# A row-scale kernel on one Trainium2 core: dot products and bias sums a tile ahead of the final products, and a new order of the last transfers

## Chip, core, metric

The kernel runs on one core of one Trainium2 chip. The metric is device time in microseconds (us). The kernel before takes 943.84 us (median of three runs, 943.83 to 944.17).

## What is computed

```python
# initial, X: 16384 x 2048 float32; alphas: 2048 x 1; bias: 2048
scale = X @ alphas
return initial * scale + X + bias
```

Each row of X gives one number, its dot product with `alphas`. The row of `initial` is multiplied by that number, and X and the bias are added. 268 MB are read and 134 MB are written; nothing is read twice.

## The kernel before

The 16384 rows are cut into 64 tiles (numbered 0 to 63 here) of 256 rows. A tile puts two neighbouring rows on each of the 128 partitions, so that a tile of X, of `initial` or of the output is 2048 KB (2.097 MB), 16 KB on a partition. There are four slots for X (`x_tiles`) and four for `initial` (`init_tiles`); tile n uses slot n mod 4. The output is written over the tile of `initial` and stored from there.

Four instruction streams are written by hand, and semaphores alone order them:

- SyncE (SP) issues the loads, in the order X0, initial 0, X1, initial 1, and so on. From tile 4 on (`load_again`, lines 85 to 94) it waits for `mixes_done` of tile n-4 before it issues X n (line 91), and for `stored` of tile n-4 before it issues `initial` n (line 94). X of tile 63 is issued at line 107, and `initial` of tile 63 comes in four pieces of 512 KB (half a row for each partition, line 111), each with a semaphore of its own. SP works through this list in order, so a wait holds back everything behind it.
- TensorE spreads `alphas` and the bias over all partitions once, at the start, into PSUM (lines 122 and 127), from two rows of 8 KB that ScalarE's queue loads.
- VectorE (DVE) does for each tile two dots (line 135, 128 x 2048 with a sum into `scales`), two shifts (line 142, X plus bias in place) and two mixes (line 151, `initial` times scale plus X). For each tile the order is dots, shifts, mixes, and then comes the next tile. Tile 63 is mixed in four pieces (line 162).
- ScalarE (ACT) computes nothing. It waits for the mixes of a tile and issues its store (line 196), and at the end the four pieces of the store of tile 63 (line 210). Then it waits for all stores.

The loads run on one DMA queue (q1, SP's) and the stores on another (q10, ACT's). Both are served by the same 16 DMA engines.

Of the kernel before, what the change touches and what calls it, by code (L numbers as in the profile page):

```python
# [7 lines left out]
PARTITIONS = 128  # L24
# [3 lines left out]
PIECES = 2  # L28
# [3 lines left out]
def rec_scale_program(nc, initial, X, alphas, bias, out):  # L32
    B, D = X.shape
# [3 lines left out]
    assert B % TILE_ROWS == 0 and D % BANK == 0 and D % PIECES == 0 and TILES % SLOTS == 0  # L37
    assert 2 * BANKS <= 8
    PASSES = TILES // SLOTS

    with ExitStack() as ctx:  # L41
# [8 lines left out]
        products = sbuf("products", [PARTITIONS, ROWS, D])  # L50
        scales = sbuf("scales", [PARTITIONS, SLOTS, ROWS])
        ones = sbuf("ones", [1, PARTITIONS])
        alphas_row = sbuf("alphas_row", [1, D])
        bias_row = sbuf("bias_row", [1, D])
        alphas_all = ctx.enter_context(nc.psum_tensor("alphas_all", [PARTITIONS, D], F32))
        bias_all = ctx.enter_context(nc.psum_tensor("bias_all", [PARTITIONS, D], F32))

# [5 lines left out]
        last_init_loaded = [sem(f"last_init_loaded{i}") for i in range(ROWS * PIECES)]  # L63
        last_stored = sem("last_stored")
        last_mixes_done = sem("last_mixes_done")
        stored = [sem(f"stored{s}") for s in range(SLOTS)]
        dots_done = sem("dots_done")
        shifts_done = sem("shifts_done")
        mixes_done = sem("mixes_done")

        def tile_of(dram, row0):

            return dram[bass.ds(row0, TILE_ROWS), :].rearrange("(p r) d -> p r d", p=PARTITIONS)

        LAST = SLOTS - 1
        LAST_ROW0 = (TILES - 1) * TILE_ROWS
        PIECE = D // PIECES

        def piece(c):
            return slice(c * PIECE, (c + 1) * PIECE)  # L80

        block = ctx.enter_context(nc.Block())

        @block.sync
        def _(sp):
            def load_again(n, s):

                row0 = n * (SLOTS * TILE_ROWS) + s * TILE_ROWS

                sp.wait_ge(mixes_done, n * (SLOTS * ROWS) + (s + 1 - SLOTS) * ROWS)  # L90
                sp.dma_start(x_tiles[:, s], tile_of(X, row0)).then_inc(x_loaded[s], DMA_DONE)

                sp.wait_ge(stored[s], n * DMA_DONE)
                sp.dma_start(init_tiles[:, s], tile_of(initial, row0)).then_inc(init_loaded[s], DMA_DONE)
# [5 lines left out]
            with sp.Fori(1, PASSES - 1) as n:  # L100
                for s in range(SLOTS):
                    load_again(n, s)
            for s in range(SLOTS - 1):
                load_again(PASSES - 1, s)

            sp.wait_ge(mixes_done, (TILES - SLOTS) * ROWS)
            sp.dma_start(x_tiles[:, LAST], tile_of(X, LAST_ROW0)).then_inc(x_loaded[LAST], DMA_DONE)
            sp.wait_ge(stored[LAST], (PASSES - 1) * DMA_DONE)
            for r in range(ROWS):
                for c in range(PIECES):  # L110
                    sp.dma_start(init_tiles[:, LAST, r, piece(c)],
                                 tile_of(initial, LAST_ROW0)[:, r, piece(c)]).then_inc(
                                     last_init_loaded[r * PIECES + c], DMA_DONE)


        @block.tensor
        def _(pe):
            pe.wait_ge(ones_ready, 1)
            pe.wait_ge(alphas_loaded, DMA_DONE)
            for b in range(BANKS):  # L120
                cols = slice(b * BANK, (b + 1) * BANK)
                nc.tensor.matmul(alphas_all[:, cols], ones[:], alphas_row[:, cols],  # L122
                                 start=True, stop=True).then_inc(alphas_spread, 1)
            pe.wait_ge(bias_loaded, DMA_DONE)
            for b in range(BANKS):
                cols = slice(b * BANK, (b + 1) * BANK)
                nc.tensor.matmul(bias_all[:, cols], ones[:], bias_row[:, cols],  # L127
                                 start=True, stop=True).then_inc(bias_spread, 1)

        @block.vector  # L130
        def _(dve):
            def dots(n, s):
                dve.wait_ge(x_loaded[s], n * DMA_DONE + DMA_DONE)
                for r in range(ROWS):
                    nc.vector.tensor_tensor_reduce(  # L135
                        out=products[:, r], in0=x_tiles[:, s, r], in1=alphas_all[:], scale=1.0,
                        scalar=0.0, op0=ALU.mult, op1=ALU.add,
                        accum_out=scales[:, s, r:r + 1]).then_inc(dots_done, 1)

            def shifts(s):  # L140
                for r in range(ROWS):
                    nc.vector.tensor_tensor(x_tiles[:, s, r], x_tiles[:, s, r], bias_all[:],  # L142
                                            ALU.add).then_inc(shifts_done, 1)

            def mixes(n, s):
                dve.wait_ge(init_loaded[s], n * DMA_DONE + DMA_DONE)
                for r in range(ROWS):
                    slices = n * (SLOTS * ROWS) + (s * ROWS + r + 1)
                    dve.wait_ge(dots_done, slices)
                    dve.wait_ge(shifts_done, slices)  # L150
                    nc.vector.scalar_tensor_tensor(  # L151
                        out=init_tiles[:, s, r], in0=init_tiles[:, s, r],
                        scalar=scales[:, s, r:r + 1], in1=x_tiles[:, s, r],
                        op0=ALU.mult, op1=ALU.add).then_inc(mixes_done, 1)

            def mix_last():
                dve.wait_ge(dots_done, TILES * ROWS)
                dve.wait_ge(shifts_done, TILES * ROWS)
                for r in range(ROWS):
                    for c in range(PIECES):  # L160
                        dve.wait_ge(last_init_loaded[r * PIECES + c], DMA_DONE)
                        nc.vector.scalar_tensor_tensor(  # L162
                            out=init_tiles[:, LAST, r, piece(c)], in0=init_tiles[:, LAST, r, piece(c)],
                            scalar=scales[:, LAST, r:r + 1], in1=x_tiles[:, LAST, r, piece(c)],
                            op0=ALU.mult, op1=ALU.add).then_inc(last_mixes_done, 1)
# [4 lines left out]
            dots(0, 0)  # L170
            dve.wait_ge(bias_spread, BANKS)
            shifts(0)
            mixes(0, 0)
            for s in range(1, SLOTS):
                dots(0, s)
                shifts(s)
                mixes(0, s)
            with dve.Fori(1, PASSES - 1) as n:
                for s in range(SLOTS):
                    dots(n, s)  # L180
                    shifts(s)
                    mixes(n, s)

            for s in range(SLOTS):
                dots(PASSES - 1, s)
                shifts(s)
                if s < LAST:
                    mixes(PASSES - 1, s)
            mix_last()

        @block.scalar
        def _(act):
            def store(n, s):

                act.wait_ge(mixes_done, n * (SLOTS * ROWS) + (s + 1) * ROWS)
                act.dma_start(tile_of(out, n * (SLOTS * TILE_ROWS) + s * TILE_ROWS),
                              init_tiles[:, s]).then_inc(stored[s], DMA_DONE)


            act.dma_start(alphas_row[:], alphas.rearrange("d a -> a d")).then_inc(alphas_loaded, DMA_DONE)  # L200
            act.dma_start(bias_row[:], bias.rearrange("(a d) -> a d", a=1)).then_inc(bias_loaded, DMA_DONE)
            with act.Fori(0, PASSES - 1) as n:
                for s in range(SLOTS):
                    store(n, s)
            for s in range(SLOTS - 1):
                store(PASSES - 1, s)
            for r in range(ROWS):
                for c in range(PIECES):
                    act.wait_ge(last_mixes_done, r * PIECES + c + 1)
                    act.dma_start(tile_of(out, LAST_ROW0)[:, r, piece(c)],  # L210
                                  init_tiles[:, LAST, r, piece(c)]).then_inc(last_stored, DMA_DONE)

            for s in range(SLOTS):
                act.wait_ge(stored[s], (PASSES if s < LAST else PASSES - 1) * DMA_DONE)
            act.wait_ge(last_stored, ROWS * PIECES * DMA_DONE)
# [26 lines left out]
```

## Time and profile before

| | |
|---|---|
| time, median of three runs | 943.84 us |
| span of the profiled execution | 942.2 us |
| around the span (943.84 - 942.2) | 1.6 us |
| VectorE busy | 859.3 us, 91% |
| TensorE busy | 14.0 us, 1% |
| DMA, mean over the span | 427 GB/s, 402.69 MB |
| VectorE idle before the dots, waiting for X | 66.6 us, 57 times |

The page divides the span into 40 slices; a digit is a busy share in tenths. A timeline row has the start, the duration, the engine with its line, the operation with output and inputs, and in brackets the idle time ahead of it with what ended it. Neighbouring equal instructions are merged into one row ("x2"). SPq and ACTq are the sequencers of SyncE and ScalarE, on which transfers are issued; such a row's duration tells nothing of the transfer's own.

### The profile page before, as it was taken

The page shows a single profiled execution, that of the slowest core. Times are in us where ns is not written, and L with a number is a line of the kernel's source. Part 1 is how long each engine was busy: PE and PEld are TensorE (multiplying, and loading weights), DVE is VectorE, ACT ScalarE, POOL GpSimd, SP SyncE. Part 2 cuts the span into 40 slices and gives each one's busy share as a digit, 9 for nine tenths or more (in the row PEclk, how much of TensorE's full clock was granted, in tenths as well). Part 3 has the DMA queues.
Part 4 walks back from the last instruction along what each step waited for, and adds up shares of the span by engine and source line. Part 5 has one row for each costly group of instructions (what it writes and reads, how often), then busy time and mean ns, then how long its engine had stood idle before and what let it go on. Part 6 is the DMA issues. An engine that isn't in the chain of part 4 may idle for free. (4 is left out here: it accounts for less than half of the span.)

```text
span 942.2 us, 1529 instructions
## 1 busy us (share of the span) xinstructions
PE 14.0 (1%) x16; PEld 5.2 (1%) x16; DVE 859.3 (91%) x515; POOL 0.2 (0%) x4
## 2 busy tenths in 40 slices
PE   5000000000000000000000000000000000000000
PEld 2000000000000000000000000000000000000000
DVE  4999999989989998899999988989889898898997
POOL 0000000000000000000000000000000000000000
DMA  9999999999999999999999999999999999999998
GB/s 383 425 429 432 433 430 431 431 434 429 431 431 434 427 433 431 431 430 431 433 430 431 431 431 431 429 433 430 431 431 432 430 431 432 430 432 431 431 431 344
DMA packets 28517, 402.69 MB, mean 427 GB/s; under 512 B 3170, under 2 KB 3170, under 8 KB 4194
## 3 DMA queue, kind: packets, MB, share of 16 engines
q1 hardware_dynamic: 18864, 268.44, 66.8%
q10 hardware_dynamic: 9652, 134.24, 33.3%
q14 instruction: 1, 0.01, 0.0%
HBM read 268.45 MB, written 134.22 MB: 427 GB/s over the span
## 5 line engine op out<-in xcount | busy, mean ns | idle before, releaser
L135 DVE CUSTOM_DVE_ANT_0 products<-x_tiles,alphas_all 128x2048 f32<-128x2048 f32 x128 | 287.6, 2284 | 76.3 <-DMA x_tiles<-in_r_X_dram 66.6
L151 DVE SCALAR_TENSOR_TENSOR init_tiles<-init_tiles,scales,x_tiles 128x2048 f32<-128x2048 f32 x126 | 290.2, 2343 | 0.0
L142 DVE TENSOR_TENSOR x_tiles<-x_tiles,bias_all 128x2048 f32<-128x2048 f32 x128 | 286.6, 2280 | 2.3 <-PE bias_all L127 2.3
L135 DVE DVE_READ_ACCUMULATOR2_ANT scales<- 128x1 f32 x128 | 10.5, 82 | 0.0
L122 PE MATMUL alphas_all<-alphas_row,ones 1*128 1x512 f32 x8 | 7.2, 1072 | 3.5 <-DMA alphas_row<-in_L_rec_alphas_dram 3.5
L127 PE MATMUL bias_all<-bias_row,ones 1*128 1x512 f32 x8 | 7.0, 1056 | 0.0
L162 DVE SCALAR_TENSOR_TENSOR init_tiles<-init_tiles,scales,x_tiles 128x1024 f32<-128x1024 f32 x4 | 4.9, 1279 | 0.1
L127 PEld LDWEIGHTS bias_all<-bias_row,ones 1*128 1x128 f32 x8 | 2.7, 333 | 4.2 <-issue 4.2
L122 PEld LDWEIGHTS alphas_all<-alphas_row,ones 1*128 1x128 f32 x8 | 2.5, 327 | 6.6 <-issue 6.6
L167 DVE MEMSET ones<- 1x128 f32 x1 | 0.2, 165 | 0.8 <-PEq L229 0.8
L229 POOL MEMSET const-bfloat16-1.0<- 128x1 bf16 x1 | 0.1, 102 | 0.0
L229 POOL MEMSET const-uint8-127<- 128x1 uint8 x1 | 0.1, 101 | 0.0
L229 POOL MEMSET const-float32-0.0<- 128x1 f32 x1 | 0.1, 99 | 0.2 <-issue 0.2
L229 POOL MEMSET const-float32-1.0<- 128x1 f32 x1 | 0.1, 98 | 0.0
## 6 DMA issues: line engine op xcount, KB each, us to landing
x_tiles<-in_r_X_dram SPq DMA_DIRECT2D x64, 2048.0 KB, 44.8
init_tiles<-in_r_initial_dram SPq DMA_DIRECT2D x63, 2048.0 KB, 38.4
out_dram<-init_tiles ACTq DMA_DIRECT2D x63, 2048.0 KB, 13.7
init_tiles<-in_r_initial_dram SPq DMA_DIRECT2D x4, 512.0 KB, 35.9
out_dram<-init_tiles ACTq DMA_DIRECT2D x4, 512.0 KB, 2.8
alphas_row<-in_L_rec_alphas_dram ACTq DMA_DIRECT2D x1, 8.0 KB
bias_row<-in_L_rec_bias_dram ACTq DMA_DIRECT2D x1, 8.0 KB
```

The lines of the kernel that those rows point to most:

```text
L122: nc.tensor.matmul(alphas_all[:, cols], ones[:], alphas_row[:, cols], start=True, stop=True).then_inc(alphas_spread, 1)
L127: nc.tensor.matmul(bias_all[:, cols], ones[:], bias_row[:, cols], start=True, stop=True).then_inc(bias_spread, 1)
L135: nc.vector.tensor_tensor_reduce(out=products[:, r], in0=x_tiles[:, s, r], in1=alphas_all[:], scale=1.0, scalar=0.0, op0=ALU.mult, op1=ALU ...
L142: nc.vector.tensor_tensor(x_tiles[:, s, r], x_tiles[:, s, r], bias_all[:], ALU.add).then_inc(shifts_done, 1)
L151: nc.vector.scalar_tensor_tensor(out=init_tiles[:, s, r], in0=init_tiles[:, s, r], scalar=scales[:, s, r:r + 1], in1=x_tiles[:, s, r], op0 ...
L162: nc.vector.scalar_tensor_tensor(out=init_tiles[:, LAST, r, piece(c)], in0=init_tiles[:, LAST, r, piece(c)], scalar=scales[:, LAST, r:r + ...
L167: nc.vector.memset(ones[:], 1.0).then_inc(ones_ready, 1)
L229: nc = _bacc.Bacc("TRN2", target_bir_lowering=False, num_devices=1)
```

## The change

The tiles, slots and sizes stay. Changed are these things:

- VectorE does the dots and shifts of tile n+1 ahead of the mixes of tile n, from tile 1 on (`dots_and_shifts`, `mixes`). Within a tile the order is dot, shift, dot, shift. The product buffer is single, and each dot waits for the dot before it.
- SyncE issues the first loads as X0, initial 0, X1, X2, initial 1, X3, initial 2, initial 3. At the end it issues X62, X63, `initial` 62, and then `initial` 63 in three pieces (1024, 512 and 512 KB). Behind these it waits for the mixes of tile 62 and issues the store of tile 62.
- ScalarE issues the stores of tiles 0 to 61 and of the three pieces of tile 63.
- The rows of `alphas` and bias are loaded as 16 parts of 128 elements with a gap of 4 elements in SBUF.

```diff
-            for s in range(SLOTS):
-                sp.dma_start(x_tiles[:, s], tile_of(X, s * TILE_ROWS)).then_inc(x_loaded[s], DMA_DONE)
-                sp.dma_start(init_tiles[:, s], tile_of(initial, s * TILE_ROWS)).then_inc(init_loaded[s], DMA_DONE)
+            load_x(0, 0)
+            load_init(0, 0)
+            load_x(1, 1)
+            for s in range(2, SLOTS):
+                load_x(s, s)
+                load_init(s - 1, s - 1)
+            load_init(SLOTS - 1, SLOTS - 1)
...
+            for n in (PREV, LAST):
+                load_x_again(n // SLOTS, n, n % SLOTS)
+            load_init_again(PREV // SLOTS, PREV, PREV_SLOT)
+            sp.wait_ge(stored[LAST_SLOT], LAST // SLOTS * DMA_DONE)
+            for i, (r, c, w) in enumerate(PIECES):
+                sp.dma_start(init_tiles[:, LAST_SLOT, r, c:c + w],
+                             tile_of(initial, LAST)[:, r, c:c + w]).then_inc(last_init_loaded[i], DMA_DONE)
+
+            sp.wait_ge(mixes_done, (PREV + 1) * ROWS)
+            sp.dma_start(tile_of(out, PREV), init_tiles[:, PREV_SLOT]).then_inc(stored[PREV_SLOT], DMA_DONE)
...
+            def dots_and_shifts(k, s):
+
+                dve.wait_ge(x_loaded[s], k * DMA_DONE + DMA_DONE)
                 for r in range(ROWS):
...
+                    dot(k * SLOTS + s, s, r)
+                    shift(s, r)
+
+            def mixes(k, s):
+                dve.wait_ge(dots_done, (k * SLOTS + s) * ROWS + ROWS)
+                dve.wait_ge(shifts_done, (k * SLOTS + s) * ROWS + ROWS)
+                dve.wait_ge(init_loaded[s], k * DMA_DONE + DMA_DONE)
...
+            mixes(0, 0)
+            dots_and_shifts(0, 1)
+            PERIODS = PREV // SLOTS
+            with dve.Fori(0, PERIODS) as k:
+
+                for s in range(1, SLOTS - 1):
+                    dots_and_shifts(k, s + 1)
+                    mixes(k, s)
+                dots_and_shifts(k + 1, 0)
+                mixes(k, SLOTS - 1)
+                dots_and_shifts(k + 1, 1)
+                mixes(k + 1, 0)
+            for n in range(PERIODS * SLOTS + 1, LAST):
+                dots_and_shifts((n + 1) // SLOTS, (n + 1) % SLOTS)
+                mixes(n // SLOTS, n % SLOTS)
             mix_last()
...
+            for n in range(STORES * SLOTS, PREV):
+                store(n // SLOTS, n % SLOTS)
+            for i, (r, c, w) in enumerate(PIECES):
+                act.wait_ge(last_mixes_done, i + 1)
+                act.dma_start(tile_of(out, LAST)[:, r, c:c + w],
+                              init_tiles[:, LAST_SLOT, r, c:c + w]).then_inc(last_stored, DMA_DONE)
```

`PREV` is 62 and `LAST` is 63; `PIECES` is row 0 whole, then the two halves of row 1.

## Rows read from the trace of the kernel before

**Rows 1.** The page: 40 slices of the span, DMA share and rate.
```profile
DMA  9999999999999999999999999999999999999998
GB/s 383 425 429 432 433 430 431 431 434 429 431 431 434 427 433 431 431 430 431 433 430 431 431 431 431 429 433 430 431 431 432 430 431 432 430 432 431 431 431 344
```

**Rows 2.** Waits of the engines: who waited for what, us, times, longest.
```profile
DVE products L135 <- DMA x_tiles<-in_r_X_dram: 66.6, 57, 1.2
```

**Rows 3.** Timeline around tiles 61 and 62: start, us, engine, line.
```profile
895.64 2.29 DVE L135 CUSTOM_DVE_ANT_0 products<-x_tiles,alphas_all 128x2048 f32<-128x2048 f32 x1 [1.22 <-DMA x_tiles<-in_r_X_dram]
...
900.06 4.48 DVE L142 TENSOR_TENSOR x_tiles<-x_tiles,bias_all 128x2048 f32<-128x2048 f32 x2
904.46 4.61 DVE L151 SCALAR_TENSOR_TENSOR init_tiles<-init_tiles,scales,x_tiles 128x2048 f32<-128x2048 f32 x2
910.25 2.29 DVE L135 CUSTOM_DVE_ANT_0 products<-x_tiles,alphas_all 128x2048 f32<-128x2048 f32 x1 [1.19 <-DMA x_tiles<-in_r_X_dram]
```

**Rows 4.** Timeline of SyncE's queue, tiles 62 and 63.
```profile
878.97 0.33 SPq L94 DMA_DIRECT2D init_tiles<-in_r_initial_dram  x1
879.84 0.33 SPq L107 DMA_DIRECT2D x_tiles<-in_r_X_dram  x1
893.64 1.75 SPq L111 DMA_DIRECT2D init_tiles<-in_r_initial_dram  x4
```

**Rows 5.** Timeline of the end: tile 63 on VectorE and its stores.
```profile
924.91 2.29 DVE L135 CUSTOM_DVE_ANT_0 products<-x_tiles,alphas_all 128x2048 f32<-128x2048 f32 x1 [1.24 <-DMA x_tiles<-in_r_X_dram]
...
933.90 4.87 DVE L162 SCALAR_TENSOR_TENSOR init_tiles<-init_tiles,scales,x_tiles 128x1024 f32<-128x1024 f32 x4
935.22 3.92 ACTq L210 DMA_DIRECT2D out_dram<-init_tiles  x4
```

**Rows 6.** Windows of 1 us at the end; last two columns DMA share, GB/s.
```profile
932.00:933.00 1.00, 0.00 (x0) 0.00 (x0) 1.00 (x1) 0.00 (x0) 1.00 0.65 274
933.00:934.00 1.00, 0.00 (x0) 0.00 (x0) 0.91 (x2) 0.00 (x0) 1.00 0.13 53
...
935.00:936.00 1.00, 0.00 (x0) 0.00 (x0) 1.00 (x2) 0.00 (x0) 1.00 0.00 0
936.00:937.00 1.00, 0.00 (x0) 0.00 (x0) 1.00 (x2) 0.00 (x0) 1.00 0.95 389
...
941.00:942.00 1.00, 0.00 (x0) 0.00 (x0) 0.00 (x0) 0.00 (x0) 1.00 0.22 82
```

**Rows 7.** Queues in 897 to 898 and in 907 to 908 us: packets, MB, share.
```profile
q1 hardware_dynamic: 23, 0.38, 88.2%
q10 hardware_dynamic: 2, 0.03, 7.6%
...
q1 hardware_dynamic: 26, 0.43, 99.3%
q10 hardware_dynamic: 16, 0.00, 0.9%
```

**Rows 8.** Timeline of the start.
```profile
0.73 0.54 ACTq L200 DMA_DIRECT2D alphas_row<-in_L_rec_alphas_dram  x1
...
3.48 7.16 PE L122 MATMUL alphas_all<-alphas_row,ones 1*128 1x512 f32 x8 [3.48 <-DMA alphas_row<-in_L_rec_alphas_dram]
...
10.68 2.29 DVE L135 CUSTOM_DVE_ANT_0 products<-x_tiles,alphas_all 128x2048 f32<-128x2048 f32 x1 [9.69 <-PE alphas_all L122]
...
26.44 2.28 DVE L135 CUSTOM_DVE_ANT_0 products<-x_tiles,alphas_all 128x2048 f32<-128x2048 f32 x1
26.69 40.34 ACTq L196 DMA_DIRECT2D out_dram<-init_tiles  x4
...
40.94 0.34 SPq L94 DMA_DIRECT2D init_tiles<-in_r_initial_dram  x1
```

**Rows 9.** Window of the first 10 us; last two columns DMA share, GB/s.
```profile
0.00:10.00 10.00, 6.52 (x8) 2.83 (x9) 0.17 (x1) 0.20 (x4) 1.00 0.85 318
```

More of the change, by code:

```diff
@@ L27 @@
 BANK = 512
-PIECES = 2
+SPRAY = 16
+PAD = 4
 DMA_DONE = 16
@@ L36, in rec_scale_program @@
     BANKS = D // BANK
-    assert B % TILE_ROWS == 0 and D % BANK == 0 and D % PIECES == 0 and TILES % SLOTS == 0
+    PREV, LAST = TILES - 2, TILES - 1
+    PREV_SLOT, LAST_SLOT = PREV % SLOTS, LAST % SLOTS
+    assert B % TILE_ROWS == 0 and D % BANK == 0 and D % SPRAY == 0
     assert 2 * BANKS <= 8
-    PASSES = TILES // SLOTS
+    PIECES = [(r, 0, D) for r in range(ROWS - 1)] + [(ROWS - 1, 0, D // 2), (ROWS - 1, D // 2, D // 2)]
     with ExitStack() as ctx:
@@ L62, in rec_scale_program @@
         init_loaded = [sem(f"init_loaded{s}") for s in range(SLOTS)]
-        last_init_loaded = [sem(f"last_init_loaded{i}") for i in range(ROWS * PIECES)]
+        last_init_loaded = [sem(f"last_init_loaded{i}") for i in range(len(PIECES))]
+        stored = [sem(f"stored{s}") for s in range(SLOTS)]
         last_stored = sem("last_stored")
-        last_mixes_done = sem("last_mixes_done")
-        stored = [sem(f"stored{s}") for s in range(SLOTS)]
         dots_done = sem("dots_done")
@@ L69, in rec_scale_program, with tile_of, bank_of_row @@
         mixes_done = sem("mixes_done")
[L71 to L80, printed above, removed]
+        last_mixes_done = sem("last_mixes_done")
+        def tile_of(dram, n):
+            return dram[bass.ds(n * TILE_ROWS, TILE_ROWS), :].rearrange("(p r) d -> p r d", p=PARTITIONS)
+        def bank_of_row(row, b):
+            parts = BANK // PART
+            return row[:, b * parts:(b + 1) * parts, :]
         block = ctx.enter_context(nc.Block())
@@ L85, in _ @@
         def _(sp):
[L86 to L94, printed above, removed]
-            for s in range(SLOTS):
-                sp.dma_start(x_tiles[:, s], tile_of(X, s * TILE_ROWS)).then_inc(x_loaded[s], DMA_DONE)
-                sp.dma_start(init_tiles[:, s], tile_of(initial, s * TILE_ROWS)).then_inc(init_loaded[s], DMA_DONE)
@@ L100, in _, with load_x @@
-            with sp.Fori(1, PASSES - 1) as n:
-                for s in range(SLOTS):
[L102 to L113, printed above, removed]
+            def load_x(n, s):
+                sp.dma_start(x_tiles[:, s], tile_of(X, n)).then_inc(x_loaded[s], DMA_DONE)
@@ new lines, in load_init, with load_x_again, load_init_again @@
+            def load_init(n, s):
+                sp.dma_start(init_tiles[:, s], tile_of(initial, n)).then_inc(init_loaded[s], DMA_DONE)
+            def load_x_again(k, n, s):
+                sp.wait_ge(mixes_done, k * (SLOTS * ROWS) + (s + 1 - SLOTS) * ROWS)
+                load_x(n, s)
+            def load_init_again(k, n, s):
+                sp.wait_ge(stored[s], k * DMA_DONE)
+                load_init(n, s)
+            load_x(0, 0)
+            load_init(0, 0)
+            load_x(1, 1)
@@ new lines, in _ @@
+            for s in range(2, SLOTS):
+                load_x(s, s)
+                load_init(s - 1, s - 1)
+            load_init(SLOTS - 1, SLOTS - 1)
+            LOADS = PREV // SLOTS
+            with sp.Fori(1, LOADS) as k:
+                for s in range(SLOTS):
+                    load_x_again(k, k * SLOTS + s, s)
+                    load_init_again(k, k * SLOTS + s, s)
+            for n in range(LOADS * SLOTS, PREV):
+                load_x_again(n // SLOTS, n, n % SLOTS)
+                load_init_again(n // SLOTS, n, n % SLOTS)
@@ new lines, in _ @@
+            for n in (PREV, LAST):
+                load_x_again(n // SLOTS, n, n % SLOTS)
+            load_init_again(PREV // SLOTS, PREV, PREV_SLOT)
[4 more added lines that the diff above has]
+            sp.wait_ge(mixes_done, (PREV + 1) * ROWS)
@@ L120, in _ @@
             for b in range(BANKS):
-                cols = slice(b * BANK, (b + 1) * BANK)
-                nc.tensor.matmul(alphas_all[:, cols], ones[:], alphas_row[:, cols],
+                nc.tensor.matmul(alphas_all[:, b * BANK:(b + 1) * BANK], ones[:], bank_of_row(alphas_row, b),
                                  start=True, stop=True).then_inc(alphas_spread, 1)
@@ L125, in _ @@
             for b in range(BANKS):
-                cols = slice(b * BANK, (b + 1) * BANK)
-                nc.tensor.matmul(bias_all[:, cols], ones[:], bias_row[:, cols],
+                nc.tensor.matmul(bias_all[:, b * BANK:(b + 1) * BANK], ones[:], bank_of_row(bias_row, b),
                                  start=True, stop=True).then_inc(bias_spread, 1)
@@ L131, in _, with dot, shift @@
         def _(dve):
-            def dots(n, s):
-                dve.wait_ge(x_loaded[s], n * DMA_DONE + DMA_DONE)
-                for r in range(ROWS):
[L135 to L140, printed above, removed]
-                for r in range(ROWS):
[L142 to L150, printed above, removed]
+            def dot(n, s, r):
+                if not isinstance(n, int) or n or r:
+                    dve.wait_ge(dots_done, n * ROWS + r)
+                nc.vector.tensor_tensor_reduce(
+                    out=products[:], in0=x_tiles[:, s, r], in1=alphas_all[:], scale=1.0,
+                    scalar=0.0, op0=ALU.mult, op1=ALU.add,
+                    accum_out=scales[:, s, r:r + 1]).then_inc(dots_done, 1)
+            def shift(s, r):
+                nc.vector.tensor_tensor(x_tiles[:, s, r], x_tiles[:, s, r], bias_all[:],
+                                        ALU.add).then_inc(shifts_done, 1)
+            def dots_and_shifts(k, s):
+                dve.wait_ge(x_loaded[s], k * DMA_DONE + DMA_DONE)
+                for r in range(ROWS):
+                    dot(k * SLOTS + s, s, r)
[4 more added lines that the diff above has]
+                dve.wait_ge(init_loaded[s], k * DMA_DONE + DMA_DONE)
+                for r in range(ROWS):
                     nc.vector.scalar_tensor_tensor(
@@ L158, in mix_last @@
                 dve.wait_ge(shifts_done, TILES * ROWS)
[L159 to L165, printed above, removed]
+                for i, (r, c, w) in enumerate(PIECES):
+                    dve.wait_ge(last_init_loaded[i], DMA_DONE)
+                    nc.vector.scalar_tensor_tensor(
+                        out=init_tiles[:, LAST_SLOT, r, c:c + w], in0=init_tiles[:, LAST_SLOT, r, c:c + w],
+                        scalar=scales[:, LAST_SLOT, r:r + 1], in1=x_tiles[:, LAST_SLOT, r, c:c + w],
+                        op0=ALU.mult, op1=ALU.add).then_inc(last_mixes_done, 1)
@@ L167, in _ @@
             nc.vector.memset(ones[:], 1.0).then_inc(ones_ready, 1)
             dve.wait_ge(alphas_spread, BANKS)
-            dots(0, 0)
+            dve.wait_ge(x_loaded[0], DMA_DONE)
+            for r in range(ROWS):
+                dot(0, 0, r)
             dve.wait_ge(bias_spread, BANKS)
-            shifts(0)
+            for r in range(ROWS):
+                shift(0, r)
             mixes(0, 0)
[L174 to L188, printed above, removed]
+            dots_and_shifts(0, 1)
[8 more added lines that the diff above has]
+                mixes(k + 1, 0)
@@ L192, in _ @@
         def _(act):
[L193 to L201, printed above, removed]
@@ L202, in _, with store @@
-            with act.Fori(0, PASSES - 1) as n:
-                for s in range(SLOTS):
[L204 to L211, printed above, removed]
+            def store(k, s):
+                act.wait_ge(mixes_done, (k * SLOTS + s) * ROWS + ROWS)
+                act.dma_start(tile_of(out, k * SLOTS + s), init_tiles[:, s]).then_inc(stored[s], DMA_DONE)
@@ new lines, in parts_of @@
+            def parts_of(vector):
+                return vector.rearrange("p (a d) -> p a d", a=SPRAY)
+            act.dma_start(alphas_row, parts_of(alphas.rearrange("d a -> a d"))).then_inc(alphas_loaded, DMA_DONE)
+            act.dma_start(bias_row, parts_of(bias.rearrange("(a d) -> a d", a=1))).then_inc(bias_loaded, DMA_DONE)
+            STORES = PREV // SLOTS
+            with act.Fori(0, STORES) as k:
+                for s in range(SLOTS):
+                    store(k, s)
+            for n in range(STORES * SLOTS, PREV):
+                store(n // SLOTS, n % SLOTS)
@@ L213, in _ @@
+            for i, (r, c, w) in enumerate(PIECES):
+                act.wait_ge(last_mixes_done, i + 1)
+                act.dma_start(tile_of(out, LAST)[:, r, c:c + w],
+                              init_tiles[:, LAST_SLOT, r, c:c + w]).then_inc(last_stored, DMA_DONE)
             for s in range(SLOTS):
-                act.wait_ge(stored[s], (PASSES if s < LAST else PASSES - 1) * DMA_DONE)
-            act.wait_ge(last_stored, ROWS * PIECES * DMA_DONE)
+                act.wait_ge(stored[s], len(range(s, LAST, SLOTS)) * DMA_DONE)
@@ L219 @@
+            act.wait_ge(last_stored, len(PIECES) * DMA_DONE)
 _INS = ['r_initial', 'r_X', 'L0_rec_alphas', 'L0_rec_bias']
```

10 lines of the change are left out of this document (7 added, 3 removed).

## The prediction

> **What bounds the kernel now.** I read the page's strip of DMA first [rows 1]. The DMA engines stand at nine tenths in every slice but the last, at about 431 GB/s from slice 4 to 39, while VectorE is busy 91% and stops 57 times for X [rows 2]. So the transfers set the pace, and the time is bytes over rate plus the stretches in which the DMA engines have nothing to do. There are 192 tile transfers (64 of X, 64 of `initial`, 64 stores) of 2.097 MB. The timeline shows the beat: dots of tile 61 start at 895.64 and those of tile 62 at 910.25 [rows 3], 14.61 us for three transfers, so one takes 4.87 us and the rate is 6.291 MB / 14.61 us = 431 GB/s. VectorE's own work for a tile runs from 895.64 to 904.46 (dots and shifts, 8.82) and to 909.07 (mixes, 4.61; 4.52 when the next instruction follows at once), so 13.34 us in a row of tiles, and it then waits 1.2 us for the next X.
>
> Next come the ends of the span, because only there can 192 equal transfers gain or lose. At the end X63 lets the dots start at 924.91, the four pieces are mixed from 933.90 to 938.77, and their stores are issued from 935.22 [rows 5]. In the windows the DMA rate falls during 932 to 934 and stays near zero until 936 [rows 6]. Counting the empty parts of the windows, (1 - 0.65) + (1 - 0.13) + about 2 for 934 to 936, some 3 us go by without transfers. Then 2.097 MB of stores run from about 936.0 to 941.2 (0.22 of the window 941 to 942 is used), which is 5.2 us at 404 GB/s, and the span ends 1.0 us later. From issue (935.22) to first bytes (936.0) is 0.8 us. VectorE makes this hole: everything else has been moved, and the last tile isn't mixed yet.
>
> **The change, part by part.** I keep every price from the rows.
>
> *Steady state.* VectorE's instructions are the same in number and size, 13.34 us a tile against a beat of 14.61. Dots and shifts of tile n+1 start when X n+1 lands, and mixes of tile n follow, 8.82 us later. So the mixes of a tile now end at X n+1's landing + 13.3 instead of X n's landing + 13.3: one beat, 14.6 us, later. Its store is issued a beat later, and so is X n+4, which waits for these mixes, and `initial` n+4, which waits for the store (issue to landing of a store: mixes of tile 59 end just ahead of 879.84, `initial` 63 is issued at 893.64, so 13.8 us [rows 4]). What covers that is the queue: X n+4 was issued about 45 us ahead of its landing (X63: 879.84 to 924.91 [rows 4, 5]) and is now issued about 30 us ahead. At the thinnest moment two tiles of loads, some 10 us of work, still wait in SP's queue. Cost nothing; without this cover it would be up to 14.6 us once, not once a tile. The added waits (each dot for the dot before it) have a shift or mixes in between, as the mixes in the old order had, which wait for shifts with one instruction in between and show no gap at 904.46 [rows 3]. Behind such a wait stands only VectorE's own list. Bounds 0 to 0.1 us each, of which some three lie in the final chain: 0 to 0.3.
>
> *The order of loads at the end.* What has to be moved before X62 is in? Before: 63 of X, 62 of `initial`, 61 stores, 186 transfers, and the dots of tile 62 start at 910.25 [rows 3]. After: the same loads, but store 60 is issued only 1.3 us before X62 lands and its bytes start late. (Store 60 before was issued at 894.4, 895.64 - 1.22 [rows 3]; in 897 to 898 the stores' queue moves its first 0.03 MB, and by 907 to 908 no bytes are left [rows 7]. So a store behind full load queues starts 3.3 us after issue and then moves for 9.7 us.) So 185 transfers come first, and tile 62 starts at 910.25 - 4.87 = 905.38. X63 follows it directly and is there about 8 us later, `initial` 62 at about 920, so VectorE waits for nothing more: dots and shifts 62 (8.82), mixes 61 (4.52), dots and shifts 63 (8.82), mixes 62 (4.61) end at 905.38 + 26.77 = 932.15. Mixes of tile 63 follow: one of 2.3 us and two of 1.2 to 1.3, the last end near 936.9, 1.9 us before 938.77.
>
> *The store queued behind the loads.* Its wait has nothing behind it on SP. It is issued at 932.15 at the earliest, where the store of tile 62 before was issued at 923.7 (the dots of tile 63 less their idle time, 924.91 - 1.24 [rows 5]), and that is the price. What else is there to move meanwhile? Before, 191 of 192 transfers were through when the hole began, at about 933.2. After, stores 62 and 63 are both outstanding, so the engines have only 190 and run dry at 933.2 - 4.87 = 928.3. First bytes of store 62 come at 932.15 + 0.8 = 932.95. The hole grows from about 3 to 4.6 us. Then 4.194 MB remain: 9.7 us at 431 GB/s, the rate of whole tiles, or 10.4 us at 404, the rate of 4 KB pieces [rows 6]. Half are whole-tile rows, a quarter 8 KB and a quarter 4 KB, so I take 10.0. The bytes end at 942.95 and the span at 943.95.
>
> Against 942.2 this is +1.75, with +1.45 and +2.15 for the two rates. The same sum for before, from 935.22, gives 935.22 + 0.8 + 5.2 + 1.0 = 942.2, which is the span itself. The Trainium skill, "DMA: Bandwidth & Descriptors", section "Anatomy of one DMA", fits a fixed 2.0 us and bytes over 436 GB/s to a transfer issued from GpSimd. By it the drain of 4.194 MB after 932.15 would take 11.6 us and the span would end at 943.8, 0.2 us sooner; the kernel before has 1.8 us fixed (0.8 + 1.0).
>
> *The start.* The first eight loads only change places. The first dot waits for TensorE until 10.68, not for X [rows 8]. Mixes of tile 0 come as before, at about 26.5. Then dots and shifts 1, dots and shifts 2, mixes 1: 26.44 + 8.82 + 8.82 + 4.61 = 48.7. Store 0 took 26.69 to 40.94, 14.25 us [rows 8], so store 1 lands at 62.9; SP then issues `initial` 5 and X6, with bytes at 63.7 to 64.3. What is there to move until then: X0 to X5, `initial` 0 to 4, stores 0 and 1, 13 transfers, 63.3 us. The first 10 us carry 318 GB/s, 3.18 MB [rows 9], as if the rate of 431 began at 2.6. So the work lasts until 65.9. The margin is 1.6 to 2.2 us, thin, and it widens by 1.2 us with each tile after. Bounds 0 to 1.0 us, mostly 0. The loads of `alphas` and bias in 16 parts lie ahead of it: 0.73 to 3.48 now [rows 8], worth from -1 to +0.5 us on VectorE's start, hidden behind that margin. The Trainium skill, same page, section "Why a DMA increments its semaphore by 16 and not by 1", says that a row which is split into a leading dimension of 16 is spread over all 16 engines. If it lands sooner the margin grows; the sum doesn't change, only the chance of the second rival.
>
> For both unknowns (waits 0 to 0.3, start 0 to 1.0) I add 0.2, so the span is 944.15. With the 1.63 us around it (943.84 - 942.21) the time is 945.8, +0.21%. The profiled execution and the median are thus treated as one case; three runs lay within 0.3 us.
>
> **The rivals.** *First, faster: VectorE's tail sets the end.* The dots of the last tile leave the tail, VectorE ends at 936.9 instead of 938.77, and if the span ends 3.4 us after VectorE as it does now (942.2 - 938.77), it is 940.3, and the time 941.9. It would decide if the DMA engines could empty stores 62 and 63 by 939.3, 4.194 MB from 932.95 in 6.35 us, 660 GB/s. No slice of the strip passes 434 [rows 1], so this speaks against it. I give it 8%.
>
> *Second, slower: the start runs dry.* If store 1 lands more than 1.6 us later than worked out, or TensorE lets VectorE start after some 12.3, DMA engines stop near 65 us; each further microsecond is lost once and shifts everything: +2.5 to +4, about 946.8 to 948. For it speaks the thin margin, against it that 14.25 us is already a store beside full queues. 12%.
>
> *Third, the lead isn't there:* X62 lands no earlier than 910.25, since its loads or stores got stuck behind each other in the shorter queue. Then everything behind is 4.87 us later, and the time 950.6. Against it speak the two tiles that stay queued. 5%.
>
> **How the numbers follow.** The forecast's mechanism, a wider hole and a longer drain, has 75%, with its own range 944.8 to 946.7. A measurement of this kernel can tell about 0.2%, 1.9 us, from no change, and the forecast of +2.0 lies on that line, so I split its 75% into 36% slower, 37% within and 2% faster (a better rate). The first rival is 8% faster. Of the second's 12%, 11% are slower and 1% within; the third's 5% are slower. Together 10% faster, 38% within, 52% slower. The rate of the slices varies by 0.1% or so when the phase of stores against loads moves, which is 1 us on either side. The range 943.4 to 948.0 leaves out the first and third rivals and the tips, some 18%.
>
> **What would show it.** In the profile after: beats of 14.6 us unchanged, with waits for X of 1.2 us a tile; X of a tile issued about 30 us ahead of landing; the dots of tile 62 near 905.4, and from there no idle on VectorE; mixes 62 ending near 932.2 and SP's last issue there; DMA near zero from about 928.4 to 933, then ten microseconds of stores. In the start, 1 us windows from 62 to 68 without a dip. The prediction fails if the dots of tile 62 start near 910, if the hole is shorter than 3 us, if windows near 65 us are empty, or if the strip's middle slices leave 430 to 432.

## The result and the profile after

The changed kernel takes 947.81 us (median of five runs, 947.73 to 947.96), the kernel before beside it 944.15 us. The ratio is 1.0041 with a 95% interval of 1.0029 to 1.0053: slower by some 0.4%, beyond what a measurement of this kernel leaves open, and about twice the +0.21% of the forecast. The profiled execution has a span of 945.9 us, 3.7 more than before. Over all later runs the kernel before has medians of 943.87 to 943.99, and I take 943.95 where I compare with experiments.

First the strip of the page, as in [rows 1].

```profile
DMA  9999999999999999999999999999999999999997
GB/s 383 425 412 406 431 432 428 432 432 432 431 431 432 431 432 431 430 430 432 431 432 431 431 431 430 430 432 430 432 430 431 431 430 432 430 431 432 430 428 323
```

The middle, from slice 5 to 39, holds 428 to 432 GB/s, where before it held 427 to 434. Two places differ: slices 3 and 4 (47 to 95 us) carry 412 and 406 where before they carried 429 and 432, and the last slice has 323 where it had 344. So there are two losses, one at the start and one at the end. The waits of the engines point to the first (to compare with [rows 2]):

```profile
DVE products L148 <- DMA x_tiles<-in_r_X_dram: 62.8, 54, 1.2
DVE products L148 <- PE alphas_all L135: 13.7, 1, 13.7
```

VectorE waits 13.7 us for the spread `alphas`, where before it waited 9.7. The timeline of the start, the answer to [rows 8]:

```profile
0.74 0.60 ACTq L219 DMA_DIRECT2D staging<-in_L_rec_alphas_dram  x1
...
7.51 7.16 PE L135 MATMUL alphas_all<-staging,ones 1*128 1x512 f32 x8 [7.51 <-DMA staging<-in_L_rec_alphas_dram]
...
14.71 2.29 DVE L148 CUSTOM_DVE_ANT_0 products<-x_tiles,alphas_all 128x2048 f32<-128x2048 f32 x1 [13.71 <-PE alphas_all L135]
...
26.12 4.62 DVE L169 SCALAR_TENSOR_TENSOR init_tiles<-init_tiles,scales,x_tiles 128x2048 f32<-128x2048 f32 x2
...
53.06 0.33 SPq L86 DMA_DIRECT2D x_tiles<-in_r_X_dram  x1
...
67.46 0.33 SPq L89 DMA_DIRECT2D init_tiles<-in_r_initial_dram  x1
```

The row of `alphas` lands at 7.5 us instead of 3.5, and everything on VectorE follows 4 us later: first dot at 14.71 instead of 10.68, mixes of tile 0 ending at 30.7, mixes of tile 1 ending just ahead of 53.06. The store of tile 1 has landed at 67.46, and only then does SyncE issue `initial` 5. The forecast had 62.9 for that, and work in the queues until 65.9. Windows of 2 us show what follows (last two columns DMA share and GB/s):

```profile
64.00:66.00 2.00, 0.00 (x0) 0.00 (x0) 2.00 (x1) 0.00 (x0) 1.00 1.01 434
66.00:68.00 2.00, 0.00 (x0) 0.00 (x0) 2.00 (x2) 0.00 (x0) 1.00 0.76 320
68.00:70.00 2.00, 0.00 (x0) 0.00 (x0) 2.00 (x3) 0.00 (x0) 1.00 0.97 401
70.00:72.00 2.00, 0.00 (x0) 0.00 (x0) 2.00 (x2) 0.00 (x0) 1.00 1.16 336
72.00:74.00 2.00, 0.00 (x0) 0.00 (x0) 2.00 (x3) 0.00 (x0) 1.00 0.81 303
```

From 66 to 74 us the engines carry 320 + 401 + 336 + 303 times 2 us, 2.72 MB, where 431 GB/s would carry 3.45. The 0.73 MB that are missing are 1.7 us. By the share column the engines are busy for 0.76 + 0.97 + 1.16 + 0.81, times 2 us, 7.4 of the 8 us, so they are hardly idle, and the two queues show what happens instead. These rows are from the windows 68 to 69 and 72 to 73:

```profile
q10 hardware_dynamic: 17, 0.28, 70.1%
...
q1 hardware_dynamic: 7, 0.11, 32.1%
```

The first is the only row of its window: from 68 to 72 us the queue of the loads moves nothing, and only the store of tile 2, issued at 66.39, is under way. `initial` 5, issued at 67.46, moves no bytes before 72, more than 4.5 us after its issue, where the forecast took 0.8 to 1.4. The rest of the run is later by the loss (the dots of tile 62 by 2.0 us against e1, below).

The tail, the answer to [rows 3] and [rows 5]:

```profile
907.31 2.29 DVE L148 CUSTOM_DVE_ANT_0 products<-x_tiles,alphas_all 128x2048 f32<-128x2048 f32 x1 [1.06 <-DMA x_tiles<-in_r_X_dram]
...
929.47 4.61 DVE L169 SCALAR_TENSOR_TENSOR init_tiles<-init_tiles,scales,x_tiles 128x2048 f32<-128x2048 f32 x2
934.00 4.74 DVE L179 SCALAR_TENSOR_TENSOR init_tiles<-init_tiles,scales,x_tiles 128x2048 f32<-128x2048 f32 x3
934.10 0.34 SPq L128 DMA_DIRECT2D out_dram<-init_tiles  x1
```

And its windows of 1 us, the answer to [rows 6]:

```profile
930.00:931.00 1.00, 0.00 (x0) 0.00 (x0) 1.00 (x1) 0.00 (x0) 1.00 0.28 111
931.00:932.00 1.00, 0.00 (x0) 0.00 (x0) 1.00 (x2) 0.00 (x0) 1.00 0.02 8
932.00:933.00 1.00, 0.00 (x0) 0.00 (x0) 1.00 (x1) 0.00 (x0) 1.00 0.00 0
933.00:934.00 1.00, 0.00 (x0) 0.00 (x0) 1.00 (x2) 0.00 (x0) 1.00 0.00 0
934.00:935.00 1.00, 0.00 (x0) 0.00 (x0) 1.00 (x2) 0.00 (x0) 1.00 0.31 131
```

The dots of tile 62 start at 907.31, 1.9 us later than forecast. From there the forecast's chain holds to the tenth: mixes of tile 62 end 26.77 us later at 934.08, and the store of tile 62 is issued at 934.10. The hole is 0.72 + 0.98 + 1 + 1 + 0.69 = 4.4 us wide (forecast 4.6), and the last stores then move for 10.2 us (forecast 10.0). So the end behaved as worked out. What was missed lies in the first 74 us.

### The profile page after: what moved, and what is told of

The parts are those of the page before. It is cut to its first block and busy times, and to the rows that moved or that the text cites. A ratio compares the mean times of both kernels' runs of the same rounds, so it can differ in the third digit from the quotient of the medians.

```text
span 945.9 us, 1552 instructions
## 1 busy us (share of the span) xinstructions
PE 14.0 (1%) x16; PEld 5.1 (1%) x16; DVE 859.1 (91%) x514; POOL 0.2 (0%) x4
## 5 line engine op out<-in xcount | busy, mean ns | idle before, releaser
L148 DVE CUSTOM_DVE_ANT_0 products<-x_tiles,alphas_all 128x2048 f32<-128x2048 f32 x128 | 292.2, 2283 | 76.5 <-DMA x_tiles<-in_r_X_dram 62.8
L154 DVE TENSOR_TENSOR x_tiles<-x_tiles,bias_all 128x2048 f32<-128x2048 f32 x128 | 292.0, 2282 | 2.2 <-PE bias_all L139 2.2
L135 PE MATMUL alphas_all<-staging,ones 1*128 1x512 f32 x8 | 7.2, 1072 | 7.5 <-DMA staging<-in_L_rec_alphas_dram 7.5
L139 PE MATMUL bias_all<-staging,ones 1*128 1x512 f32 x8 | 7.0, 1056 | 0.0
L179 DVE SCALAR_TENSOR_TENSOR init_tiles<-init_tiles,scales,x_tiles 128x1024 f32<-128x1024 f32 (+1 forms) x3 | 4.7, 1632 | 0.0
L139 PEld LDWEIGHTS bias_all<-staging,ones 1*128 1x128 f32 x8 | 2.7, 332 | 4.2 <-issue 4.2
L135 PEld LDWEIGHTS alphas_all<-staging,ones 1*128 1x128 f32 x8 | 2.5, 325 | 10.6 <-issue 10.6
```

The source lines that it names most:

```text
L135: nc.tensor.matmul(alphas_all[:, b * BANK:(b + 1) * BANK], ones[:], bank_of_row(alphas_row, b), start=True, stop=True).then_inc(alphas_spr ...
L139: nc.tensor.matmul(bias_all[:, b * BANK:(b + 1) * BANK], ones[:], bank_of_row(bias_row, b), start=True, stop=True).then_inc(bias_spread, 1)
L148: nc.vector.tensor_tensor_reduce(out=products[:], in0=x_tiles[:, s, r], in1=alphas_all[:], scale=1.0, scalar=0.0, op0=ALU.mult, op1=ALU.ad ...
L179: nc.vector.scalar_tensor_tensor(out=init_tiles[:, LAST_SLOT, r, c:c + w], in0=init_tiles[:, LAST_SLOT, r, c:c + w], scalar=scales[:, LAST ...
```

## Experiments

### The rows as before (e1), the 16 parts alone (e2)

```diff
 e1, against the changed kernel:
-        alphas_row, bias_row = staged(0), staged(1)
+        alphas_row = sbuf("alphas_row", [1, D])
+        bias_row = sbuf("bias_row", [1, D])
...
-            act.dma_start(alphas_row, parts_of(alphas.rearrange("d a -> a d"))).then_inc(alphas_loaded, DMA_DONE)
+            act.dma_start(alphas_row[:], alphas.rearrange("d a -> a d")).then_inc(alphas_loaded, DMA_DONE)
```

> The changed kernel with the alphas and bias rows loaded as before, one contiguous row each. Theory R (the rows in 16 parts land 4 us late, VectorE starts 4 us late and the transfers run dry near 66 to 73 us): first dot near 10.7 us, no dip in the windows near 66 us, dots of tile 62 near 905.4, hole near 930 as wide as in the changed kernel (4.4 us), time 945.8 to 946.1, some 1.9 us below the changed kernel and 1.9 above the kernel before. Rival Q (the shorter queue of loads costs the dip whatever the start is): the dip stays, time 947.8.

945.62 us, ratio 1.0018 (1.0009 to 1.0027). The first dot starts at 9.67, the windows of 2 us from 62 to 76 us stay between 397 and 475 GB/s, and the tail begins where the forecast had it (905.38, and 932.15 for the end of the mixes; this is e1's timeline):

```profile
905.27 2.29 DVE L141 CUSTOM_DVE_ANT_0 products<-x_tiles,alphas_all 128x2048 f32<-128x2048 f32 x1 [1.08 <-DMA x_tiles<-in_r_X_dram]
...
927.42 4.61 DVE L162 SCALAR_TENSOR_TENSOR init_tiles<-init_tiles,scales,x_tiles 128x2048 f32<-128x2048 f32 x2
```

So the loss of 3.9 us (947.81 - 943.95) splits in two: 1.7 us (945.62 - 943.95) for the orders of VectorE and of the transfers, and 2.2 us (947.81 - 945.62) for the loads of the rows.

```diff
 e2, against the kernel before:
-            act.dma_start(alphas_row[:], alphas.rearrange("d a -> a d")).then_inc(alphas_loaded, DMA_DONE)
+            act.dma_start(alphas_row, parts_of(alphas.rearrange("d a -> a d"))).then_inc(alphas_loaded, DMA_DONE)
```

The bias row is changed the same way.

> The kernel before with the rows loaded in 16 parts and nothing else changed. Theory R: first dot near 14.7 us instead of 10.68, but in the old order the queues hold enough work until the first store has landed near 45 us, so no dip and the time stays within 0.3 us of the kernel before (943.8 to 944.3). Rival (a late start of VectorE costs by itself, in any order): 2 us more, 946.

943.92 us, ratio 1.0 (0.9991 to 1.0009): nothing. VectorE starts even later than in the changed kernel; the row is from e2's timeline.

```profile
14.79 2.29 DVE L150 CUSTOM_DVE_ANT_0 products<-x_tiles,alphas_all 128x2048 f32<-128x2048 f32 x1 [13.79 <-PE alphas_all L137]
```

In the old order the late start is covered; in the new one it isn't. The cost belongs to the two edits together.

### Why 16 parts are late (e5, e6)

In which window do the small packets move? These are the rows of the stores' queue, which carries the two rows at the start: first the kernel before, 1 to 2 us.

```profile
q10 hardware_dynamic: 1, 0.01, 8.5%
```

Then the changed kernel, 5 to 6 us and 6 to 7 us:

```profile
q10 hardware_dynamic: 12, 0.01, 2.0%
...
q10 hardware_dynamic: 21, 0.00, 1.7%
```

The single 8 KB packet of the kernel before moves at once. The small packets of the changed kernel were issued at the same time (0.74 us) and move only after 5 us. The row of the bias, which the kernel before issues at 1.31 us, is also one contiguous packet, and it moves only from 6 to 7 us (kernel before):

```profile
q10 hardware_dynamic: 1, 0.01, 1.9%
```

So one packet isn't enough to be early. Two experiments look for the cause.

```diff
 e5, against the changed kernel:
+            sp.wait_ge(alphas_loaded, DMA_DONE)
             load_x(0, 0)
```

> The changed kernel, but SyncE issues X0 only when the alphas row has landed. Theory P (the 16 parts are slow only because they stand behind packets of X0, eight of 16 KB on each engine): the row lands near 3 us instead of 7.5, all loads start some 2.3 us later, the first dot comes near 10.2 us, no dip near 66 to 73, and the time is e1's plus the 2.3 us of delay, 947.5 to 948.3. Rival (16 parts of 512 bytes are slow by themselves): the row still needs 6 us and more, first dot near 14.7, loads start 6 us late, time 951 or more.

947.69 us. All packets of both rows now move within 2 to 3 us (e5's queue of that window), and TensorE starts at 2.88:

```profile
q10 hardware_dynamic: 64, 0.02, 8.2%
```

X0 is issued at 2.76 instead of 0.74, and the time is e1's plus 2.07. There is no dip near 66. So the parts aren't slow by themselves; they are late when the first tile's packets are on the same engines.

```diff
 e6, against the changed kernel:
-SPRAY = 16
+SPRAY = 4
```

> The changed kernel with the rows in 4 parts of 512 elements instead of 16 of 128. Theory P: what counts is whether a part gets to its engine before X0's packets; with 4 parts the row lands between the 3.5 us of one part and the 7.5 us of 16, and the time follows the start by theory R: below a first dot of about 12.5 us no dip and 945.6, at 14.7 us 947.8, in between linearly. Rival (the start has no part in it): 947.8 whatever the first dot.

947.73 us. TensorE starts at 7.43, as late as with 16 parts, so there is no graded effect of the number of parts: four are as late as sixteen. My guess of a landing in between was wrong. Only the contiguous row of `alphas` gets ahead; the contiguous row of the bias, issued 0.6 us later, doesn't. That fits a packet that is early only when it comes to its engine ahead of X0's, but the runs don't show on which engine a packet falls, and the cause stays open.

### Is it the late start (e9, e10, e12, e13)?

Here the rows are plain, and VectorE is held back ahead of its first dot by instructions that nobody reads.

```diff
 against e1, with n = 1, 2, 3 and 4:
+            for i in range(n):
+                nc.vector.tensor_tensor(products[:], x_tiles[:, 0, 0], alphas_all[:],
+                                        ALU.add).then_inc(spent, 1)
+                dve.wait_ge(spent, i + 1)
```

> e1 (the changed kernel with plain rows) with one extra VectorE instruction of a shift's size (2.3 us) ahead of the first dot, into the product buffer, that nobody reads. Theory R with the margin worked out from e1 (first store-1 landing at 62.4 with a first dot at 9.7, work in the queues until 65.9, 0.8 to 1.4 us from issue to bytes, so 2.1 to 2.7 us of room): first dot near 12.0 to 12.4, the margin just used up, 945.6 to 946.2. Rival (no threshold, a late start costs one for one in this order): 948.

> e1 with two such extra instructions, a first dot near 14.3 to 14.8, as late as in the changed kernel, but with plain rows. Theory R: the dip near 66 to 73 us is back and the time is 947.4 to 948.0. Rival (the dip comes from the 16 parts themselves and not from the late start): no dip, 945.6.

945.72 and 945.68 us. The first is the number of theory R, but it tests little: the mixes of tile 0 end at 26.2 where they end at 25.7 in e1, because in e1, as in the changed kernel, VectorE stops for 2.2 us until the bias is spread, and the extra instruction only fills this stop. The second isn't as theory R had it: the first dot comes at 14.88, later than in the changed kernel, and nothing is lost. The mixes of tile 0 end at 28.6, not 30.7, since here too the stop for the bias is gone. The start of the first dot was the wrong thing to go by. What counts is when the mixes of tiles 0 and 1 end and their stores are issued. So two more, corrected for that:

> e1 (plain rows) with three extra VectorE instructions ahead of the first dot. With two, the mixes of tile 0 ended at 28.6 us (the bias was there by then) where they end at 30.7 in the changed kernel, so the store of tile 1 landed at 65.3 and not at 67.5. Theory R, sharpened: what counts is when the first two stores land, and the queues hold work until about 66.2. With three the mixes of tile 0 end at 30.9, store 1 lands near 67.6, the dip near 66 to 73 is back and the time is 947.5 to 948.2, with plain rows. Rival (the dip comes from the 16 parts themselves): 945.7.

> e1 with four such extra instructions. Theory R: above the threshold each further microsecond is lost once and in full, so 2.3 us more than with three, 949.8 to 950.6. Rival (the loss is a single fixed dip): 947.7 again. Rival (the 16 parts): 945.7.

948.12 and 950.12 us. Below stand the issue of X5, which is when the mixes of tile 1 have ended, the issue of `initial` 5, which is when the store of tile 1 has landed, and a window near it, first with two extra instructions (e10, time 945.68):

```profile
50.95 0.33 SPq L80 DMA_DIRECT2D x_tiles<-in_r_X_dram  x1
65.30 0.33 SPq L83 DMA_DIRECT2D init_tiles<-in_r_initial_dram  x1
...
66.00:68.00 2.00, 0.00 (x0) 0.00 (x0) 2.00 (x3) 0.00 (x0) 1.00 1.06 451
```

With three (e12, 948.12):

```profile
53.19 0.33 SPq L80 DMA_DIRECT2D x_tiles<-in_r_X_dram  x1
67.30 0.33 SPq L83 DMA_DIRECT2D init_tiles<-in_r_initial_dram  x1
...
66.00:68.00 2.00, 0.00 (x0) 0.00 (x0) 2.00 (x2) 0.00 (x0) 1.00 0.54 229
```

With four (e13, 950.12):

```profile
55.52 0.33 SPq L80 DMA_DIRECT2D x_tiles<-in_r_X_dram  x1
69.21 0.33 SPq L83 DMA_DIRECT2D init_tiles<-in_r_initial_dram  x1
...
68.00:70.00 2.00, 0.00 (x0) 0.00 (x0) 2.00 (x2) 0.00 (x0) 1.00 0.38 156
```

Against e10, e12 loses 2.4 us and e13 4.4. Go by the issue of X5: 48.02 in e1 and 50.95 in e10 cost the same, 945.6 to 945.7. Then 52.98 (e6) has 947.73, 53.06 (the changed kernel) 947.81, 53.19 (e12) 948.12 and 55.52 (e13) 950.12. From 50.95 on the start moves by 4.6 us and the time by 4.4, nearly one for one, so the margin ends near 51. The runs with parts and those with plain rows lie on one line, so the parts need no other effect than the late start. By the issue of `initial` 5 the points lie less well (66.69 in e6 costs 2.1 us, 67.46 in the changed kernel 2.2), and e13 has an earlier dip as well (311 and 360 GB/s in the windows from 58 to 62). X5, the store of tile 1 and, 13.3 us later, the store of tile 2 all follow from the same mixes, and these runs don't separate them.

### What the orders cost (e4, e11, e7, e8)

```diff
 e4, against e1:
-            for n in (PREV, LAST):
-                load_x_again(n // SLOTS, n, n % SLOTS)
-            load_init_again(PREV // SLOTS, PREV, PREV_SLOT)
+            load_x_again(PREV // SLOTS, PREV, PREV_SLOT)
+            load_init_again(PREV // SLOTS, PREV, PREV_SLOT)
+            load_x_again(LAST // SLOTS, LAST, LAST_SLOT)
```

The last pieces are four and the store of tile 62 is ScalarE's, as before.

> Dots and shifts a tile ahead as in the changed kernel, plain rows, but the last loads in the old order X62, initial 62, X63, initial 63 in four pieces, and the store of tile 62 from ScalarE's queue. Theory (the hole comes from the mixes of tile 62 lying behind dots and shifts of tile 63, which here have to wait for X63 besides): VectorE waits for X63 about 1.3 us, the mixes of tile 62 end 1 to 1.5 us later than in e1 and the time is 1 to 1.5 us above e1, 947 to 947.5. Rival (the new load order is what costs): at or below e1, 944 to 946.

947.11 us, 1.5 above e1. VectorE waits once more for X, of tile 63 (e4's timeline), and by the windows the hole grows to 5.8 us:

```profile
919.91 2.29 DVE L139 CUSTOM_DVE_ANT_0 products<-x_tiles,alphas_all 128x2048 f32<-128x2048 f32 x1 [1.19 <-DMA x_tiles<-in_r_X_dram]
```

The mixes of tile 62 end 1.3 us later than in e1. What the fourth piece adds to the 1.5 isn't separated from that.

```diff
 e11, against the kernel before (order of the last loads):
-X62, initial 62, X63, initial 63
+X62, X63, initial 62, initial 63
```

> The kernel before with one change: X62, X63, initial 62, initial 63 as the order of the last loads. VectorE's order is the old one. Theory: the mixes of tile 62 now wait for initial 62 behind X63, some 5 to 6 us of idle on VectorE, the tail shifts by 4 to 5 us and the time is 948 to 949.5. Rival (X63 being there early makes up for it, since its dots no longer wait): 943.5 to 945.

948.41 us, 4.5 above the kernel before. The mixes of tile 62 now stand behind a load that was put off (e11's timeline):

```profile
924.80 4.62 DVE L157 SCALAR_TENSOR_TENSOR init_tiles<-init_tiles,scales,x_tiles 128x2048 f32<-128x2048 f32 x2 [5.76 <-DMA init_tiles<-in_r_initial_dram]
```

VectorE's order with the old last loads is thus worth +3.2 us (e4), the order of the last loads alone +4.5 (e11), and both together only +1.7 (e1). X63 ahead of `initial` 62 pays only for a VectorE that wants X63 first.

```diff
 e7, against e1:
-            sp.wait_ge(mixes_done, (PREV + 1) * ROWS)
-            sp.dma_start(tile_of(out, PREV), init_tiles[:, PREV_SLOT]).then_inc(stored[PREV_SLOT], DMA_DONE)
...
-            for n in range(STORES * SLOTS, PREV):
+            for n in range(STORES * SLOTS, LAST):
```

> e1 (the changed kernel with plain rows) with the store of tile 62 issued from ScalarE's queue, as the kernel before does, instead of behind the last loads on SyncE's. Theory (both queues are empty when the mixes of tile 62 end, so its place is worth nothing): within 0.3 us of e1, 945.3 to 945.9. Rival (two queues drain the last stores better than one): 1 us or more slower than e1.

945.60 us against e1's 945.62. Both queues are empty when that store is issued, and the queue that it is put on is worth nothing.

```diff
 e8, against e1:
+            act.wait_ge(x_loaded[LAST_SLOT], (LAST // SLOTS + 1) * DMA_DONE)
             for n in range(STORES * SLOTS, PREV):
```

> e1 with the stores of tiles 60 and 61 held until X of tile 63 has landed. Theory H: in this order VectorE has its inputs anyway and works without a stop from the dots of tile 62 on, so only the landing of X62 counts; store 60 is issued after it either way, so the dots of tile 62 stay near 905.3, the mixes of tile 62 end near 932 and the store of tile 62 is as late as in e1: 945.3 to 946. Rival (holding stores is a gain in any order): 2 us less, 943.6.

945.68 us, dots of tile 62 at 905.31: no change. X63 lands at 910.2, so the edit moves only the store of tile 60, from 904.22 to 910.21; the store of tile 61 is issued at 918.8 in both. The hole isn't made by the store of tile 60 taking the loads' place.

### A version that beats both (e3)

```diff
 e3, against the kernel before:
+            act.wait_ge(x_loaded[LAST], PASSES * DMA_DONE)
             for s in range(SLOTS - 1):
                 store(PASSES - 1, s)
```

> The kernel before, where ScalarE's queue waits for X of tile 63 to land before it issues the stores of tiles 60, 61 and 62. Theory H (the end is a hole in the transfers because VectorE gets its last inputs late, while stores that nobody waits for go ahead of them): the dots of tile 63 start near 914 to 918 instead of 924.9, the hole of 3 us near 934 goes, time 940.8 to 941.5. Rival (stores held back only pile up at the end, and the end of the span is the later by them): 944 or more.

942.15 us, ratio 0.998 (0.9971 to 0.9989). In the old order the tail of VectorE hangs on the landings of X62 and X63. Held stores let these loads through, and VectorE runs without a stop; dots of tile 63 start at 922.26 instead of 924.91. By the two windows below (of e3), what is left of the hole is (1 - 0.84) + (1 - 0.66) = 0.5 us:

```profile
932.00:933.00 1.00, 0.00 (x0) 0.00 (x0) 1.00 (x2) 0.00 (x0) 1.00 0.84 360
933.00:934.00 1.00, 0.00 (x0) 0.00 (x0) 1.00 (x2) 0.00 (x0) 1.00 0.66 270
```

The gain is 1.8 us where I expected 2.5 to 3, and the dots of tile 63 were not free to start at 914 to 918: X63 had landed at 915, but from tile 61 on VectorE itself is the chain, at 13.34 us a tile. By volume the stores would be through at 938.6, but their last packets straggle: 242 GB/s in the window 938 to 939, and four packets (0.01 MB) in the one behind it, the last near 939.2. The span ends 1.1 us after them, at 940.3, much as in the kernel before (1.0). So some 0.6 us of the missing gain is this straggling; why the last packets trail stays open.

## Why the prediction was right and where it failed

- *The steady state costs nothing:* right. The page gives 30.0 us from issue to landing of X (forecast 30), with 1.2 us of wait a tile. The middle of the strip is unchanged too, though the band of 430 to 432 that the prediction set for it was too narrow: the kernel before has slices of 427 and 434 itself.
- *X62 lands one transfer earlier, at 905.38:* right with plain rows (905.27 in e1). In the changed kernel it was 907.31, by the loss at the start.
- *From the dots of tile 62 on VectorE doesn't stop, 26.77 us to the end of mixes 62:* right, to the hundredth in e1 (905.27 to 932.03) and in the changed kernel.
- *Hole of 4.6 us, drain of 10.0 us:* 4.4 and 10.2. The forecast's total of 945.8 is close to e1's 945.62. For the kernel before, the prediction lets the hole begin at 933.2, where the windows that it counts give 932 + 0.65 + 0.13 = 932.8; from there the sum gives 927.9 for the changed kernel, and e1's windows 928.3.
- *The drain by the fit.* From the issue at 934.10 to the end the trace has 11.8 us (945.9 - 934.1). The Trainium skill, "DMA: Bandwidth & Descriptors", section "Anatomy of one DMA", gives a fixed 2.0 us and bytes over 436 GB/s, by which an estimate for the 4.194 MB is 11.6 us. The trace agrees within 0.2 us, although these are four transfers from SyncE and ScalarE and the fit is for one from GpSimd.
- *The start, 0.2 us on average:* this step failed. "The loads of `alphas` and bias in 16 parts" were priced at "from -1 to +0.5 us on VectorE's start". They cost +4.0 us there (first dot at 14.71 against 10.68), more than the margin that was worked out, and the term came to 2.2 us (947.81 - 945.62) where the sum had 0.2 for this and the added waits. The bound had no row behind it on the side of loss: what stands in front of a transfer of 8 KB was left out. The trace before had rows for it. A store behind full load queues starts 3.3 us after its issue [rows 7], and the row of the bias, issued at 1.31, moves only from 6 to 7 us.
- *The margin near 65 us:* its size was right. The prediction let the mixes of tile 1 end at 48.7 with 1.6 to 2.2 us of room, and the runs lose nothing with X5 issued at 50.95 and 2.1 us at 52.98. The place and the one-for-one loss were the second rival's, and it had 12%; the dip came at 66 to 74 us, one microsecond at 131 GB/s (66 to 67) and then 4 in which only a store moved. The count of 13 transfers leaves the store of tile 2 out. The rival came true together with the forecast's mechanism, where the chances set them as alternatives: +1.7 and +2.2 add up. (Its lower end is misadded too: 943.84 + 2.5 is 946.3, not 946.8. And its first sign, a first dot after some 12.3, is wrong by e10, which has 14.88 and loses nothing.)
- *First rival, VectorE's earlier end decides:* wrong. With plain rows VectorE ends at 936.7, earlier than the 938.77 before, and the time is 1.7 us longer.

The range of 943.4 to 948.0 held the time, since it takes that rival in: the loss came out at nearly twice the forecast's, for a reason that the forecast's sum had put at next to nothing.

## What to carry to other kernels

In a kernel bound by transfers, find the moments in which the queues hold least and write down how many microseconds of work are left there; a reordering that moves nothing in the middle spends that margin at the start and at the end. Price a small early transfer by what is issued beside it on the same engines, not by its bytes. Before the last tiles, hold back the stores that nobody waits for rather than reorder the loads, if the compute engine still waits for those loads: that gained 1.8 us in the old order (e3) and nothing in the new one (e8).

## What the runs showed of the hardware that was not expected

- An 8 KB row as one contiguous packet, issued at the same moment as a 2 MB tile, let TensorE start at 2.4 to 3.5 us. In 4 or 16 parts, issued at the same moment, it was 7.4 to 7.6 us, and in 16 parts alone 2.9 us. A contiguous row issued 0.6 us behind the first moved only from 6 to 7 us. The Trainium skill, "DMA: Bandwidth & Descriptors", section "Why a DMA increments its semaphore by 16 and not by 1", says that such a split spreads a row over the engines. The 64 packets for both rows where there had been a few fit that, though no row here shows the engines, and here it made the row later.
- A load queue that has run empty can stay so while a store moves: `initial` 5, issued at 67.46 in the changed kernel, moved no bytes before 72.
- A whole-tile store with both queues empty began 0.6 us after its issue (934.10, with 0.31 of the window 934 to 935 used).
- The span ended 1.0 us after the last bytes of the last small store in the kernel before and in the changed one, and 1.1 us in e3.
